# Ternary weights of a decoder kernel: which of VectorE's two clipping steps writes the bf16 tile

## The chip, the cores and the metric

The kernel runs on the eight cores of one Trainium2 chip. Each core computes the same program on its own share of the data and no core waits for another, so the time that counts is the device time of the slowest core, in microseconds. Each core has five engines with queues of their own: TensorE (PE, matrix products into PSUM), VectorE (DVE), ScalarE (ACT), GpSimd (POOL) and SyncE (SP, which here issues the DMA transfers). An engine works through its own queue in order; it waits for others through semaphores.

## The reference

Two decoder layers act on x of shape (4, 512, 512) in fp32. Layer 0 is a causal attention, a cross attention with a context, and a gated MLP of width 2048 whose hidden values are thinned 2 of 4. Layer 1 is a latent attention, a state-space scan, and an MLP of width 1408 whose weights are rounded to three values. The change touches only how those ternary weights are made:

```python
def _weight_quant(w):
    scale = 1.0 / jnp.clip(jnp.mean(jnp.abs(w)), 1e-05, None)
    wq = jnp.clip(jnp.round(w * scale), -1.0, 1.0) / scale
    return w + jax.lax.stop_gradient(wq - w)

h = jax.nn.silu(_bitlinear(x, w1)) * _bitlinear(x, w2)
return _bitlinear(h, w3)
```

## The kernel before, in words

Each core takes 256 of the 512 positions of one batch. The stages run one after the other, with a barrier between them: context and scan inputs, attention of layer 0 with the cross attention, the gated MLP of layer 0 (`stage_ffn0`), latent down projections, latent attention beside the scan, and the last stage with the ternary MLP.

The ternary weights of the last stage are made much earlier, inside `stage_ffn0`, beside the work of the layer-0 MLP. Three weight matrices of 128 x 5632 are cut into 24 chunks of 128 x 704 fp32 values. A chunk q goes this way, over four buffers each of `traw` (fp32, printed as ternary_raw) and `tq` (bf16, printed as ternary_quant):

- SyncE loads it (line 892), once the buffer's old chunk q-4 is quantised.
- ScalarE multiplies by one over the mean and adds the constant MAGIC = 12582912.0, in place (line 1005). At that size an fp32 number has no fraction left, so the sum is rounded to a whole number. It signals `t_scaled`.
- VectorE, first step (line 1089): subtract MAGIC and take the minimum with 1, in place in fp32. It signals `t_step`.
- VectorE, second step (line 1093): take the maximum with -1, read from fp32 and written to the bf16 tile. Ahead of it stands the wait for the store of chunk q-4, which read the same bf16 buffer. It signals `t_quant`.
- SyncE stores the bf16 tile to DRAM (line 897), from where the last stage reads it.

`stage_ffn0` works through the hidden width in 16 pieces (n = 0 to 15), four to a group c. Nothing plans the order: it is written out in the code of each engine.

- **TensorE** makes gate and up products of piece n, 24 matmuls (ffn_g, ffn_u; printed as line 106 to 108, the helper's), then waits for VectorE before piece n+2, since there are two PSUM banks of each: `pe.wait_ge(s["h"], n - 1)`. After the four pieces of group c it makes the down product of group c-1, 48 matmuls (ffn_o); these need VectorE's ffn_hh (line 112, a helper's line).
- **ScalarE** rounds the weights to their high part (lines 960 and 967), makes the silu (line 999, ffn_sg), and scales the ternary chunks of the piece.
- **VectorE**, for piece n: the steps of the 2-of-4 selection of the previous group (compare line 1025, ranks 1034 and 1041, select 1048), the gate product ffn_h (line 1110), part of a softplus for the scan (1062 to 1074, ffn_series), then the ternary chunks of the piece. Of these there are 2, 2, 2, 2 in the first four pieces, then 0, 1, 1, 2, then 1, 1, 2, 2, and 1, 1, 2, 2.
- **GpSimd** subtracts the high parts of the weights (printed as line 112, ffn_wgu and ffn_wd) and prepares scan inputs (931 to 938).
- **SyncE** issues all loads and stores of the stage in one queue; the store of a ternary chunk and the load of the chunk that comes four later stand next to each other, between the loads of the MLP's weights.

Of the kernel before, what the change touches and what calls it, by code (L numbers as in the profile page):

```python
# [20 lines left out]
ALU = mybir.AluOpType  # L21
# [48 lines left out]
MAGIC = 12582912.0  # L70
# [766 lines left out]
def stage_ffn0(nc, g):  # L837
    with ExitStack() as ctx:
        sb, ps, sems = tensors(nc, ctx)
        s = sems("ffn0", "wg_hi wg_lo wd_load0 wd_load1 wd_hi wd_lo gu_ps sg h a cm t1 t2 hs h_hi h_lo down o_ps x_add ln soft sum dt du input "  # L840
                         "t_load0 t_load1 t_load2 t_load3 ones t_tot t_mean t_mrec t_scaled t_step t_quant t_store0 t_store1 t_store2 t_store3")
# [15 lines left out]
        NT_BUF = 4  # L857
        traw, tq = sb("ternary_raw", [P, NT_BUF, CH]), sb("ternary_quant", [P, NT_BUF, CH], BF16)
# [22 lines left out]
        with nc.Block() as block:  # L881
# [130 lines left out]
            def _(dve):  # L1012
# [71 lines left out]

                def ternary(q):

                    raw = traw[:, q % NT_BUF]
                    dve.wait_ge(s["t_scaled"], q + 1)
                    dve.tensor_scalar(raw, raw, MAGIC, 1.0, ALU.subtract, ALU.min).then_inc(s["t_step"], 1)
                    dve.wait_ge(s["t_step"], q + 1)  # L1090
                    if q >= NT_BUF:
                        dve.wait_ge(t_store[q % NT_BUF], 16 * (q // NT_BUF))
                    dve.tensor_scalar(tq[:, q % NT_BUF], raw, -1.0, None, ALU.max).then_inc(s["t_quant"], 1)  # L1093

                dve.memset(magic[:], MAGIC)
                dve.memset(ones[:], 1.0).then_inc(s["ones"], 1)
# [5 lines left out]
                for c in range(C0):  # L1102
                    for j in range(M):
                        if c:
                            for step in beside[j]:
                                step(c - 1)
                        dve.wait_ge(s["sg"], M * c + j + 1)
                        if c >= 2:
                            dve.wait_ge(s["h_lo"], c - 1)
                        dve.tensor_tensor(h[:, c % 2, j], sg[:, j % 2], up[j % 2][:], ALU.mult).then_inc(s["h"], 1)  # L1110
                        if c and j == 2:
                            h_lo(c - 1)
                        softplus(c, j)
                        for q in chunks(M * c + j):
                            ternary(q)
# [1205 lines left out]
```

## Time and profile before

| | |
|---|---|
| median of 3 runs | 786.49 us (782.34 to 801.95) |
| the profiled execution | 786.88 us |
| its span on the slowest core, core 3 | 785.1 us (the eight: 774.2 to 785.1) |
| busy in that span: TensorE / VectorE / GpSimd / ScalarE | 631.7 / 572.6 / 440.8 / 409.9 us |
| VectorE on the ternary chunks: line 1093, line 1089 | 29.4 us and 18.4 us, 24 instructions each |

Slices of the page, 40 of 19.6 us each; `stage_ffn0` lies in slices 10 to 19 (181 to about 358 us), counted from 1:

```profile
PE   4357688557959999985669899999999998998545
DVE  4993866523999898983834869687778778786666
ACT  4566655346535343415534756565665757575322
POOL 0330755312695474502513988887887978788610
PEclk9757999776867878877876999999999999999859
```

Each digit is the busy share of a slice in tenths; PEclk is the TensorE clock that was granted, in tenths of the full 2.4 GHz. A page row of a group of instructions reads: line, engine, operation, tile written and tiles read, count, then busy time in total and of one, then the idle time of the engine just before them and what ended it.

### The profile page before, as it was taken

How to read it: one execution, taken by the hardware profiler on the slowest of the kernel's cores; microseconds unless marked ns; L12 is line 12 of the kernel's file. 1: busy time of each engine (PE TensorE's matmuls, PEld its weight loads, DVE VectorE, ACT ScalarE, POOL GpSimd, SP SyncE). 2: the span in 40 equal slices, each digit the busy share in tenths (PEclk: the TensorE clock that was granted, in tenths of full speed). 3: DMA queues.
4: the chain of work that ended last, by engine and by line, in shares of the span. 5: the costliest groups of instructions: out<-in, count | busy, mean ns of one | idle time of the engine just before them, and what ended most of it. 6: DMA issues, size and time to landing. Idle time of an engine off the chain costs nothing. (4 is left out here: it accounts for less than half of the span.)

```text
span 785.1 us, 8287 instructions; the slowest of 8 cores (774.2 to 785.1 us)
## 1 busy us (share of the span) xinstructions
PE 631.7 (80%) x2610; PEld 459.6 (59%) x2610; DVE 572.6 (73%) x849; ACT 409.9 (52%) x731; POOL 440.8 (56%) x382
## 2 busy tenths in 40 slices
PE   4357688557959999985669899999999998998545
PEld 3237577436748878865555565666666565765322
DVE  4993866523999898983834869687778778786666
ACT  4566655346535343415534756565665757575322
POOL 0330755312695474502513988887887978788610
PEclk9757999776867878877876999999999999999859
DMA  9303224245763535224054323233232330300050
GB/s 260 108 8 118 74 56 130 74 127 169 240 206 92 176 124 153 79 75 114 1 104 75 89 59 77 67 79 73 68 78 73 73 78 21 86 27 17 0 221 27
DMA packets 33738, 74.15 MB, mean 94 GB/s; under 512 B 5744, under 2 KB 10992, under 8 KB 33184
## 3 DMA queue, kind: packets, MB, share of 16 engines
q1 hardware_dynamic: 33696, 73.63, 33.7%
q8 instruction: 21, 0.34, 0.2%
q14 instruction: 21, 0.17, 0.1%
HBM read 62.41 MB, written 4.92 MB: 86 GB/s over the span
## 5 line engine op out<-in xcount | busy, mean ns | idle before, releaser
L1746 DVE TENSOR_TENSOR_SCAN scan_state<-scan_da,scan_state 128x512 f32<-128x512 f32 x64 | 104.6, 1635 | 18.9 <-POOL scan_state L1564 12.3
L1564 POOL TENSOR_TENSOR scan_state<-scan_u,scan_rows_b 128x512 f32<-128x512 f32 x64 | 91.4, 1429 | 0.0
L1584 POOL TENSOR_TENSOR scan_state<-scan_state,scan_rows_c 128x256 f32<-128x256 f32 x64 | 54.5, 852 | 61.2 <-DVE scan_state L1746 61.2
L1586 POOL TENSOR_TENSOR scan_y<-scan_y,scan_state 128x256 f32<-128x256 f32 x64 | 69.1, 1080 | 5.0
L112 POOL TENSOR_TENSOR ffn_wgu<-down_raw,ffn_wgu 128x1024 fp32r<-128x1024 f32 x14 | 38.3, 2736 | 56.3 <-ACT ffn_wgu L960 56.3
L1728 DVE TENSOR_REDUCE pair_nmax<-pair_s 128x1 f32<-128x512 f32 x64 | 43.6, 681 | 35.0 <-PE pair_s L1846 35.0
L1896 PE MATMUL pair_o<-pair_pt,pair_v 128*128 128x512 f32 x128 | 57.7, 594 | 0.1
L1626 ACT ACTIVATE pair_probs<-pair_s,pair_nmax 128x512 f32<-128x512 f32 x64 | 44.0, 688 | 15.2 <-DVE pair_nmax L1728 15.2
L1622 ACT ACTIVATE scan_da<-scan_dt,scan_a_all 128x512 f32<-128x512 f32 x64 | 46.6, 730 | 1.1 <-DVE scan_state L1746 1.1
L1655 ACT COPY pair_pt<-pair_t 128x512 f32<-128x512 f32 x64 | 37.7, 588 | 12.0 <-PE pair_t L1873 12.0
L106 PE MATMUL pair_s<-pair_kn,pair_qn 128*128 128x512 f32 x64 | 32.7, 511 | 11.3 <-DVE pair_qn L1723 9.7
L1873 PE MATMUL pair_t<-ident,pair_probs 128*128 128x128 f32 x256 | 40.9, 284 | 0.0
L106 PE MATMUL ffn_g<-ffn_xt,ffn_wgu 128*128 128x512 f32 x64 | 30.1, 470 | 13.5 <-DVE ffn_h L1110 12.0
L112 POOL TENSOR_TENSOR pair_w<-pair_raw_q,pair_w 128x384 fp32r<-128x384 f32 x24 | 28.9, 1207 | 18.8 <-ACT pair_w L1424 18.8
L1873 PEld LDWEIGHTS pair_t<-ident,pair_probs 128*128 128x128 f32 x256 | 31.7, 145 | 13.3 <-issue 8.9
L1896 PEld LDWEIGHTS pair_o<-pair_pt,pair_v 128*128 128x128 f32 x128 | 24.1, 189 | 25.2 <-issue 23.0
L1631 ACT ACTIVATE pair_probs<-pair_probs,pair_prec 128x512 f32<-128x512 f32 x32 | 23.0, 723 | 28.7 <-DVE pair_prec L1732 28.7
L610 POOL TENSOR_TENSOR att_prod<-att_q,att_kv 128x512 f32<-128x512 f32 x16 | 20.3, 1289 | 25.1 <-ACT att_kv L536 18.3
L106 PE MATMUL pair_g<-latent_cq,pair_w 128*128 128x512 f32 x72 | 30.5, 423 | 4.4 <-PEq L81 3.6
L112 POOL TENSOR_TENSOR ffn_wd<-ffn_draw,ffn_wd 128x512 fp32r<-128x512 f32 x16 | 26.2, 1636 | 10.8 <-ACT ffn_wd L967 10.8
L106 PE MATMUL ffn_o<-ffn_wd,ffn_hh 128*128 128x512 f32 x64 | 28.1, 439 | 3.0 <-DVE ffn_hh L112 3.0
L1093 DVE TENSOR_SCALAR ternary_quant<-ternary_raw 128x704 bf16<-128x704 f32 x24 | 29.4, 1227 | 0.8
(364 smaller groups left out, 2037.3 us busy)
## 6 DMA issues: line engine op xcount, KB each, us to landing
down_raw<-in_ffn_w SPq DMA_DIRECT2D x24, 352.0 KB, 3.2
ternary_raw<-in_ffn_w SPq DMA_DIRECT2D x24, 352.0 KB, 4.4
down_raw<-in_ffn_w SPq DMA_DIRECT2D x16, 512.0 KB, 5.0
pair_raw_q<-in_pair_w SPq DMA_DIRECT2D x8, 576.0 KB, 3.8
wq_dram<-ternary_quant SPq DMA_DIRECT2D x24, 176.0 KB, 2.2
wq<-wq_dram SPq DMA_DIRECT2D x3, 1408.0 KB, 9.9
ffn_draw<-in_ffn_w SPq DMA_DIRECT2D x16, 256.0 KB, 4.2
pair_raw_o<-in_pair_w SPq DMA_DIRECT2D x8, 512.0 KB, 4.7
```

The lines of the kernel that those rows point to most:

```text
L106: pe.matmul(out, a[0], b[0], start=start, stop=False)
L112: return engine.tensor_tensor(out, full, hi.bitcast(F32), ALU.subtract)
L1564: pool.tensor_tensor(st[:, m % 3], g.u[:, ct], rows_b[:, n % NROW], ALU.mult).then_inc(s["dbu"], 1)
L1584: pool.tensor_tensor(own, own, rows_c[:, n % NROW], ALU.mult).then_inc(s["z"], 1)
L1586: pool.tensor_tensor(g.y[:, ct], g.y[:, ct], own, ALU.add).then_inc(s["y"], 1)
L1622: act.activation(da[:, n % 2], g.dt[:, n % CT], ACT.Exp, scale=a_all[:, n % CT, n // CT:n // CT + 1]).then_inc(s["da"], 1)
L1626: act.activation(pr_[:, q], sc[q % 2][:], ACT.Exp, bias=nmax[:, q:q + 1], accum_out=psum_[:, q:q + 1]).then_inc(s["exp"], 1)
L1655: act.copy(pt[:, :, q * P:(q + 1) * P], tb[q % 2][:].rearrange("p (k q) -> p k q", k=NP)).then_inc(s["pt_in"], 1)
L1728: dve.tensor_reduce(nmax[:, q:q + 1], sc[q % 2][:], AX_X, ALU.max, negate=True).then_inc(s["nmax"], 1)
L1746: dve.tensor_tensor_scan(st[:, n % 3], da[:, n % 2], st[:, n % 3], 0.0, ALU.mult, ALU.add).then_inc(s["scan"], 1)
L1873: turned = pe.transpose(tb[q % 2][:, k * P:(k + 1) * P], pr_[:, q, k * P:(k + 1) * P], g.ident[:])
L1896: done = pe.matmul(ob[0][:], v[:, k, u * DV:(u + 1) * DV], pt[:, k], start=k == 0, stop=k == NP - 1)
```

## The change

VectorE's two steps swap their clips and the place where the type changes. The first now subtracts MAGIC and takes the maximum with -1, reads the fp32 tile and writes the bf16 tile. The second takes the minimum with 1 on the bf16 tile, in place. The values in between are whole numbers of a few units, and the end values are -1, 0 and 1 as before. Because the first step already writes the bf16 tile, the wait for its old store stands ahead of the first step. The number and order of the instructions of every engine stay as they are.

```diff
                 def ternary(q):
 
-                    raw = traw[:, q % NT_BUF]
+                    out = tq[:, q % NT_BUF]
                     dve.wait_ge(s["t_scaled"], q + 1)
-                    dve.tensor_scalar(raw, raw, MAGIC, 1.0, ALU.subtract, ALU.min).then_inc(s["t_step"], 1)
-                    dve.wait_ge(s["t_step"], q + 1)
                     if q >= NT_BUF:
                         dve.wait_ge(t_store[q % NT_BUF], 16 * (q // NT_BUF))
-                    dve.tensor_scalar(tq[:, q % NT_BUF], raw, -1.0, None, ALU.max).then_inc(s["t_quant"], 1)
+
+                    dve.tensor_scalar(out, traw[:, q % NT_BUF], MAGIC, -1.0, ALU.subtract, ALU.max).then_inc(s["t_step"], 1)
+                    dve.wait_ge(s["t_step"], q + 1)
+                    dve.tensor_scalar(out, out, 1.0, None, ALU.min).then_inc(s["t_quant"], 1)
```

In VectorE's queue, the end of piece n = 2 with the chunks 4 and 5, the first that reuse a buffer. The names behind "waits" are those of an earlier holder of the same semaphore: ctx_a_lo is `t_scaled`, ctx_t1 is `t_step`, ctx_t3 and ctx_conv are the stores of chunks 0 and 1. Before:

```order
L1074 SCALAR_TENSOR_TENSOR ffn_series<-soft_t,ffn_series 128x512 [waits ctx_k_ps]
L1089 TENSOR_SCALAR ternary_raw<-ternary_raw 128x704 [waits ctx_a_lo]
L1093 TENSOR_SCALAR ternary_quant<-ternary_raw 128x704 [waits ctx_t3,ctx_t1]
L1089 TENSOR_SCALAR ternary_raw<-ternary_raw 128x704 [waits ctx_a_lo]
L1093 TENSOR_SCALAR ternary_quant<-ternary_raw 128x704 [waits ctx_conv,ctx_t1]
L1110 TENSOR_TENSOR ffn_h<-ffn_sg,ffn_u 128x512 [waits ctx_small_load]
```

And in the changed kernel:

```order
L1074 SCALAR_TENSOR_TENSOR ffn_series<-soft_t,ffn_series 128x512 [waits ctx_k_ps]
L1092 TENSOR_SCALAR ternary_quant<-ternary_raw 128x704 [waits ctx_t3,ctx_a_lo]
L1094 TENSOR_SCALAR ternary_quant<-ternary_quant 128x704 [waits ctx_t1]
L1092 TENSOR_SCALAR ternary_quant<-ternary_raw 128x704 [waits ctx_conv,ctx_a_lo]
L1094 TENSOR_SCALAR ternary_quant<-ternary_quant 128x704 [waits ctx_t1]
L1111 TENSOR_TENSOR ffn_h<-ffn_sg,ffn_u 128x512 [waits ctx_small_load]
```

The rows stand in the same places. The tiles differ, and the wait for the store has gone from the second step of a chunk to its first.

## Rows read from the trace of the kernel before

**Rows 1.** The page's first line: the span of the core shown, and of all.
```profile
span 785.1 us, 8287 instructions; the slowest of 8 cores (774.2 to 785.1 us)
```

**Rows 2.** Busy time of each engine by stretch of core 3; then granted clock, DMA share, GB/s.
```profile
core 3: us, PE busy (x) PEld busy (x) DVE busy (x) ACT busy (x) POOL busy (x), PEclk, DMA share, GB/s
181.00:231.00 50.00, 39.61 (x144) 32.11 (x144) 39.62 (x40) 27.52 (x33) 31.74 (x16) 0.76 0.71 226
231.00:280.00 49.00, 46.95 (x169) 38.21 (x170) 46.62 (x48) 18.12 (x22) 28.55 (x14) 0.78 0.42 136
280.00:341.00 61.00, 58.11 (x216) 47.72 (x215) 56.82 (x72) 25.41 (x30) 29.90 (x16) 0.80 0.42 128
```

**Rows 3.** TensorE's timeline: start, duration, then the idle time before it and its releaser.
```profile
231.09 0.76 PE L106 MATMUL ffn_g<-ffn_xt,ffn_wgu 128*128 128x512 f32 x1 [8.71 <-DVE ffn_h L1110]
...
279.82 0.52 PE L106 MATMUL ffn_g<-ffn_xt,ffn_wgu 128*128 128x512 f32 x1 [1.86 <-DVE ffn_h L1110]
...
341.08 0.55 PE L106 MATMUL ffn_o<-ffn_wd,ffn_hh 128*128 128x512 f32 x1 [2.97 <-DVE ffn_hh L112]
```

**Rows 4.** Instructions on the ternary tiles: shortest, median, longest ns, first and last start, form.
```profile
L1089 DVE TENSOR_SCALAR ternary_raw<-ternary_raw x24: 512/522/1611, 195.1 to 332.5; 128x704 f32<-128x704 f32 x24
L1093 DVE TENSOR_SCALAR ternary_quant<-ternary_raw x24: 526/642/2689, 195.6 to 333.0; 128x704 bf16<-128x704 f32 x24
```

**Rows 5.** The ternary stores of line 897: time to landing, then one in SyncE's timeline.
```profile
DMA to landing us min/median/max: 1.8/2.2/7.7
...
202.50 0.33 SPq L897 DMA_DIRECT2D wq_dram<-ternary_quant  x1
```

**Rows 6.** VectorE by form: busy us, mean ns of one, idle before.
```profile
L1064 DVE TENSOR_TENSOR ffn_series<-ffn_series,soft_t 128x512 f32<-128x512 f32 x4 | 2.8, 692 | 0.1
...
L1041 DVE TENSOR_TENSOR ffn_rank<-ffn_ge,ffn_rank 128x512 bf16<-128x512 bf16 x3 | 1.2, 413 | 0.0
```

**Rows 7.** VectorE's timeline to the gate product at 230.27 (stretch A).
```profile
195.64 2.69 DVE L1093 TENSOR_SCALAR ternary_quant<-ternary_raw 128x704 bf16<-128x704 f32 x1
...
205.80 0.52 DVE L1089 TENSOR_SCALAR ternary_raw<-ternary_raw 128x704 f32<-128x704 f32 x1
206.35 0.53 DVE L1093 TENSOR_SCALAR ternary_quant<-ternary_raw 128x704 bf16<-128x704 f32 x1
206.80 0.68 DVE L1110 TENSOR_TENSOR ffn_h<-ffn_sg,ffn_u 128x512 f32<-128x512 f32 x1
...
209.72 0.52 DVE L1089 TENSOR_SCALAR ternary_raw<-ternary_raw 128x704 f32<-128x704 f32 x1
...
213.39 1.01 DVE L1089 TENSOR_SCALAR ternary_raw<-ternary_raw 128x704 f32<-128x704 f32 x1
...
222.61 7.74 DVE L1034 TENSOR_TENSOR ffn_rank<-ffn_ge 128x512 bf16<-128x512 bf16 x4
230.27 0.67 DVE L1110 TENSOR_TENSOR ffn_h<-ffn_sg,ffn_u 128x512 f32<-128x512 f32 x1
230.87 0.41 DVE L1062 TENSOR_SCALAR ffn_series<-soft_t 128x512 f32<-128x512 f32 x1
```

**Rows 8.** GpSimd's timeline over the same stretch.
```profile
195.54 2.39 POOL L112 TENSOR_TENSOR ffn_wgu<-down_raw,ffn_wgu 128x1024 fp32r<-128x1024 f32 x1 [1.39 <-ACT ffn_wgu L960]
...
228.63 1.44 POOL L112 TENSOR_TENSOR ffn_wd<-ffn_draw,ffn_wd 128x512 fp32r<-128x512 f32 x1
```

**Rows 9.** ScalarE's scaling of ternary chunk 6.
```profile
212.01 0.98 ACT L1005 ACTIVATE ternary_raw<-ternary_raw,ternary_magic,ternary_mrec 128x704 f32<-128x704 f32 x1 [1.12 <-DMA ternary_raw<-in_ffn_w]
```

**Rows 10.** VectorE's timeline where the stretches B and C begin.
```profile
262.63 1.43 DVE L1034 TENSOR_TENSOR ffn_rank<-ffn_ge 128x512 bf16<-128x512 bf16 x4
266.03 0.69 DVE L1110 TENSOR_TENSOR ffn_h<-ffn_sg,ffn_u 128x512 f32<-128x512 f32 x1 [1.97 <-ACT ffn_sg L999]
...
268.25 2.60 DVE L1093 TENSOR_SCALAR ternary_quant<-ternary_raw 128x704 bf16<-128x704 f32 x1
...
307.27 0.69 DVE L1110 TENSOR_TENSOR ffn_h<-ffn_sg,ffn_u 128x512 f32<-128x512 f32 x1 [2.35 <-ACT ffn_sg L999]
```

## The prediction

> **What bounds the kernel now.** I read the page's head first. The profiled execution took 786.88 us, 1.8 us more than the span of 785.1 us of its slowest core [rows 1], and 0.4 us more than the median of 786.49 us, so a sum made against it can be read against the median as well. The cores end between 774.2 and 785.1 us: 11 us of spread, in which a few us can vanish.
>
> Then the stretches of the stage that holds the change [rows 2]. From 231 to 280 us TensorE is busy 46.95 of 49.00 us, from 280 to 341 us 58.11 of 61.00. VectorE is nearly as full, 46.62 and 56.82. So TensorE bounds the stage where nothing makes it wait, and VectorE sits close behind. VectorE's savings count only where TensorE waits for VectorE. TensorE's timeline has the places [rows 3]: 8.71 us before 231.09, 1.86 before 279.82 (both for the gate product ffn_h) and 2.97 before 341.08 (for ffn_hh).
>
> Each wait ends a stretch in which VectorE never rests; I call them by letters.
> - **A**, to the gate product at 230.27 [rows 7]: VectorE works without a gap from chunk 0's second step at 195.64 on, through chunks 0 to 7.
> - **B**, from the gate product at 266.03, which itself waited for ScalarE and so for TensorE [rows 10], to the next one at 279.00: one chunk.
> - **C**, from the gate product at 307.27, again after a wait for ScalarE, to the ffn_hh that ends the wait of 2.97 us: six chunks.
> The other nine chunks lie between 231 and 307 us where TensorE runs on without waiting. Their saving is hidden beside its matmuls and ends as idle time of VectorE.
>
> **What one chunk costs before and after.** The shortest first step takes 512 ns and the shortest second one 526 ns [rows 4]. Undisturbed, the second starts 0.55 us after the first (205.80 to 206.35) and the next instruction 0.45 us after the second (206.35 to 206.80) [rows 7]: 1.00 us for a chunk.
> - The first step now writes bf16. The old second step read fp32 and wrote bf16 at 526 ns, the old first one wrote fp32 at 512: +0.01 us.
> - The second step now reads and writes bf16. No row has a one-input VectorE instruction with bf16 on both sides. What fp32 does: 512 elements take 0.41 us, at 230.87 [rows 7], 704 take 0.512, so 0.53 ns an element and some 0.14 us fixed; 704 elements stream for 0.37 us. The ends: the stream costs nothing any more, -0.37 us; or it falls to the rate of a two-input fp32 instruction, 692 ns for 512 elements [rows 6], some 1.04 ns an element, +0.36 us. The nearest row is the two-input pair: 692 ns in fp32, 413 in bf16 at the same 512 elements [rows 6]. There bf16 halves the stream. I take the same half of 0.37 us: -0.18 us.
> - Sum: -0.17 us a chunk, 4.1 us of VectorE for 24.
> The Trainium skill, "VectorE: DVE Perf Modes", section on the perf-mode tier table, has a scalar operation on bf16 in SBUF at four elements a cycle against two for fp32, with about 150 cycles fixed; for 704 elements that gives 340 ns as an estimate, 0.19 us below the 526 ns of the row, and the sum would be 0.2 us lower by it.
>
> **The moved wait.** The store of chunk q-4 must now have landed before the first step, 0.55 us earlier than before; behind it in VectorE's queue would stand the rest of the piece and the next gate product. Stores land in 1.8 to 7.7 us, median 2.2. The tightest pair that I find is the store of chunk 1, issued at 202.50 [rows 5], and the first step of chunk 5 at 209.72 [rows 7]: 7.2 us. The longest landing met with the tightest pair gives 0.5 us, the median gives none. What covers it otherwise is the load of the same chunk, which is issued behind that store and still has ScalarE's 0.98 us behind it. I take 0, with 0.5 as the other end.
>
> **What reaches the path.**
> - A: chunks 0 to 5 could save 6 x 0.17 = 1.0 us by 213.39, but chunk 6 was scaled only at 212.01 + 0.98 = 212.99 after a wait for its load [rows 9], so 0.40 passes surely; more only as far as SyncE reloads earlier. Chunks 6 and 7 add 0.34. I take 0.75, between 0.3 and 1.4.
> - B: 0.17.
> - C: 6 x 0.17 = 1.0.
> Together 1.9 us: 786.88 - 1.9 = 785.0 us. The clock should not change it: the three waits shrink by a us at most and stay.
>
> **The port that GpSimd and VectorE share** makes this sum uncertain. A second step started at 195.64 and took 2.69 us in place of 0.53, to 198.33 [rows 7]; a GpSimd instruction ran from 195.54 to 197.93 [rows 8], and the step ended 0.40 us after it. The four rank instructions at 222.61 need 1.43 us undisturbed (that is what they take at 262.63 [rows 10]) and took 7.74 [rows 7]: GpSimd worked to 230.07 [rows 8], VectorE had its last result at 230.35. Each got in only between two GpSimd instructions. I expect the saving to come through on the mean there, since the two engines take turns and the turns get shorter, but it comes in steps.
>
> **The rivals.**
> 1. *The saving is swallowed by the turns.* If VectorE merely reaches GpSimd's next instruction earlier and waits longer, A ends when GpSimd ends (230.07) and gives 0, B too (its step of 2.60 us at 268.25 is held in the same way [rows 10]), and C gives only what comes after GpSimd's last instruction, two chunks, 0.34 us. Time 786.5 us. For it: the rank instructions ended with GpSimd. Against it: a GpSimd instruction held by a shorter step starts earlier as well. The Trainium skill, "SBUF — State Buffer", section "Who interferes with whom", has that pair of ports as a lock held for a whole instruction, also by scalar operations in the two-port modes; the trace agrees (2.69 in place of 0.53 us).
> 2. *One turn earlier.* VectorE reaches the comparisons before a GpSimd instruction that held it, and A ends one such instruction (1.4 to 2.8 us) sooner than the sum has it: 785.0 - 2.0 = 783.0 us.
> 3. *One turn later: slower.* Arriving 0.2 to 0.7 us earlier, a VectorE instruction meets a GpSimd instruction that it used to follow. It decides at A's rank instructions and at the selection in B. The price is one GpSimd instruction at A, 2.8 us at most, and one at B, 1.7: 785.0 + 4.5 = 789.5 us. For it: the turns are chaotic. Against it: a shift can as well go the other way, which is rival 2.
> 4. *The change does not do what it says*: the bf16 step takes 0.53 us as the fp32 one did. Then only the +0.01 us and the wait are left: 786.9 us. At the slow end of the price (+0.36 us), 15 chunks x 0.36 = 5.4 us more: 792.3 us. Against the slow end: the bf16 rank instructions, also in place, run at the faster rate [rows 6].
>
> **How the numbers follow.** Forecast (gain of 1.2 to 2.7 us) 0.46; swallowed 0.22; one turn earlier 0.11; one turn later 0.12; bf16 step not shorter 0.06; slow end 0.03. The predicted time is the forecast's, 785.0 us. The range reaches to rivals 2 and 3 with some 2.5 us below and 1.5 us above for the place of the median, as the runs before alone differ by 4 us between their two lower ones: 780.5 to 791.0. About 2% (15.7 us) is what a measurement of this kernel can tell from no change. To be 2% faster the change would have to save four times VectorE's whole 4.1 us; to be slower by as much it would need six more GpSimd turns on the path. Only something unseen does either: faster 0.01, within 0.96, slower 0.03.
>
> **What would show it.** In the profile after: the second step's shortest time near 0.35 us, the first's at 0.53; both lines together from 47.8 us to about 44 us busy; still as many long ones, 2 to 2.8 us, wherever GpSimd works. TensorE's idle time before the down product near 341 us shorter than 2.97 by about 1.0 us, before 279.8 by 0 to 0.2, before 231 by 0.3 to 1.4. No idle time of VectorE before its first step that a DMA ends. The prediction is wrong if the second step stays at 0.53 us, if the last wait does not shrink, or if the stage changes by more than 4 us.

## The result and the profile after

The changed kernel took 779.11 us (median of 10 runs, 777.11 to 785.61), the kernel before 782.64 us beside it (10 runs, 781.36 to 801.95). The ratio of the two is 0.9959, 95% interval 0.994 to 0.9978: 3.2 us faster, between 1.7 and 4.7. A second session, told below, gave 0.9949 (0.9929 to 0.9969), 4.0 us. Within 2% this is no change; it is clear of the noise all the same. In some executions the granted clock falls on one die or on both and the time rises to 792 us and more; the ratios leave these out. The prediction had 785.0 us with a gain of 1.9 us, and its range ended at 780.5 us. So the direction was right, the gain somewhat too small and the time below the range.

The page after, its span and the slices of TensorE, VectorE and the granted clock (core 4 is the slowest now):

```profile
span 779.2 us, 8287 instructions; the slowest of 8 cores (772.4 to 779.2 us)
...
PE   4367698557849989966669889999999898998545
...
DVE  4993966632999999974635869687878778786665
...
PEclk9756999777979999987776999999999999999859
```

VectorE's digits hardly moved. The clock's did: in the 12th to the 20th slice, where the page before reads 678788778, this one reads 799999877. That is the stage that holds the change, and it is the first thing to explain.

The two steps of core 4, as shortest, median and longest ns; then a stretch of VectorE's timeline (start, duration):

```profile
L1092 DVE TENSOR_SCALAR ternary_quant<-ternary_raw x24: 515/522/2727, 196.5 to 326.4; 128x704 bf16<-128x704 f32 x24
L1094 DVE TENSOR_SCALAR ternary_quant<-ternary_quant x24: 343/418/2493, 197.1 to 327.0; 128x704 bf16<-128x704 bf16 x24
...
207.30 0.52 DVE L1092 TENSOR_SCALAR ternary_quant<-ternary_raw 128x704 bf16<-128x704 f32 x1
207.86 0.34 DVE L1094 TENSOR_SCALAR ternary_quant<-ternary_quant 128x704 bf16<-128x704 bf16 x1
208.12 0.68 DVE L1111 TENSOR_TENSOR ffn_h<-ffn_sg,ffn_u 128x512 f32<-128x512 f32 x1
...
211.41 2.49 DVE L1094 TENSOR_SCALAR ternary_quant<-ternary_quant 128x704 bf16<-128x704 bf16 x1
```

The first step writes bf16 in 515 ns at the shortest, as the old pair's did (512 and 526 [rows 4]). The second, bf16 in and out, takes 343 ns: 183 less than the 526 it replaces. From 207.30 to 208.12 a chunk costs 0.82 us; the prediction had 1.00 before and 0.83 after. The step at 211.41 took 2.49 us: some steps are still held, as the 2.69 us one was before, beside GpSimd [rows 7, 8]. Busy time of both lines is 43.9 us (21.8 and 22.1), where the prediction had 47.8 fall to about 44.

Busy time by stretch of the same core, columns as in [rows 2]:

```profile
core 4: us, PE busy (x) PEld busy (x) DVE busy (x) ACT busy (x) POOL busy (x), PEclk, DMA share, GB/s
231.00:278.00 47.00, 42.38 (x170) 33.79 (x171) 46.59 (x50) 18.98 (x22) 28.60 (x14) 0.93 0.50 142
278.00:335.00 57.00, 51.52 (x217) 41.27 (x215) 54.92 (x72) 25.17 (x30) 28.80 (x16) 0.95 0.49 137
```

TensorE is busy 42.38 of 47.00 us where it had been busy 46.95 of 49.00 [rows 2], at a granted clock of 0.93 in place of 0.78. VectorE now fills its time almost to the end, 46.59 of 47.00. TensorE's waits say the same (start, duration, idle before and what ended it):

```profile
277.58 0.47 PE L106 MATMUL ffn_g<-ffn_xt,ffn_wgu 128*128 128x512 f32 x1 [3.47 <-DVE ffn_h L1111]
277.89 0.39 PE L107 MATMUL ffn_g<-ffn_xt,ffn_wgu 128*128 128x512 f32 x1
278.12 0.39 PE L108 MATMUL ffn_g<-ffn_xt,ffn_wgu 128*128 128x512 f32 x1
...
278.66 0.63 PE L107 MATMUL ffn_g<-ffn_xt,ffn_wgu 128*128 128x512 f32 x1
279.09 0.63 PE L108 MATMUL ffn_g<-ffn_xt,ffn_wgu 128*128 128x512 f32 x1
...
334.87 0.79 PE L106 MATMUL ffn_o<-ffn_wd,ffn_hh 128*128 128x512 f32 x1 [4.61 <-DVE ffn_hh L112]
```

The prediction said that the last two waits would shrink from 1.86 and 2.97 us [rows 3] by 0 to 0.2 and by 1.0. They are 3.47 and 4.61: they grew, and the kernel is faster. The wait before the products near 231 us, which was to shrink by 0.3 to 1.4 from 8.71, is 11.32 us on this core; over the eight cores it lies between 7.8 and 10.1 us in the profile before and between 8.4 and 11.3 here. The two rows from 277.89 are 0.23 us apart; the 0.43 us from 278.66 on were there before as well, 1.5 us after the wait of 1.86. The first pair before was 0.26 us apart:

```profile
280.18 0.43 PE L107 MATMUL ffn_g<-ffn_xt,ffn_wgu 128*128 128x512 f32 x1
280.44 0.43 PE L108 MATMUL ffn_g<-ffn_xt,ffn_wgu 128*128 128x512 f32 x1
```

TensorE did its work in less time, so it waited longer for a VectorE that had itself become only a little quicker.

### The profile page after: what moved, and what is told of

The parts are those of the page before. It is cut to its first block and busy times, and to the rows that moved or that the text cites. A ratio compares the mean times of both kernels' runs of the same rounds, so it can differ in the third digit from the quotient of the medians.

```text
span 779.2 us, 8287 instructions; the slowest of 8 cores (772.4 to 779.2 us)
## 1 busy us (share of the span) xinstructions
PE 615.4 (79%) x2610; PEld 443.1 (57%) x2610; DVE 568.6 (73%) x849; ACT 409.8 (53%) x731; POOL 440.4 (57%) x382
## 5 line engine op out<-in xcount | busy, mean ns | idle before, releaser
L106 PE MATMUL ffn_g<-ffn_xt,ffn_wgu 128*128 128x512 f32 x64 | 28.5, 445 | 19.7 <-DVE ffn_h L1111 18.3
L1656 ACT COPY pair_pt<-pair_t 128x512 f32<-128x512 f32 x64 | 37.7, 589 | 10.1 <-PE pair_t L1874 10.1
L106 PE MATMUL pair_s<-pair_kn,pair_qn 128*128 128x512 f32 x64 | 32.5, 507 | 11.4 <-DVE pair_qn L1724 9.7
L1897 PEld LDWEIGHTS pair_o<-pair_pt,pair_v 128*128 128x128 f32 x128 | 24.1, 189 | 25.2 <-issue 23.0
L106 PE MATMUL pair_g<-latent_cq,pair_w 128*128 128x512 f32 x72 | 30.8, 427 | 4.4 <-PEq L81 3.6
L106 PE MATMUL ffn_o<-ffn_wd,ffn_hh 128*128 128x512 f32 x64 | 26.1, 407 | 4.6 <-DVE ffn_hh L112 4.6
L107 PE MATMUL pair_g<-latent_cq,pair_w 128*128 128x512 f32 x72 | 29.2, 406 | 0.0
```

The source lines that it names most:

```text
L106: pe.matmul(out, a[0], b[0], start=start, stop=False)
L1656: act.copy(pt[:, :, q * P:(q + 1) * P], tb[q % 2][:].rearrange("p (k q) -> p k q", k=NP)).then_inc(s["pt_in"], 1)
L1897: done = pe.matmul(ob[0][:], v[:, k, u * DV:(u + 1) * DV], pt[:, k], start=k == 0, stop=k == NP - 1)
```

## The experiments

Two theories stood after this. **V**: the clock is a matter of the execution and not of the kernel; at the higher clock VectorE bounds the stage, and each of the 24 chunks counts. **K**: the change itself makes the chip grant more. A third, the prediction's own, was that only the 15 chunks on stretches A, B and C count.

One measure serves for all runs: the time on VectorE from one gate product to another, for each of the eight cores, with the median here. h0, h4 and so on are the gate products of piece 0, 4 and so on; hh is the first ffn_hh of the last group (339.80 us in the profile before). h0 to h4 is stretch A, h8 to h9 is B, h12 to hh is C; the two others are those where the prediction saw nothing to gain. "Clock" is the granted clock from h4 to hh. Runs 1 to 4 were taken on one chip and 5 to 8 on another, each beside the kernel before; for the first two profiles the record names no chip.

| kernel | h0-h4 (8 chunks) | h4-h8 (4) | h8-h9 (1) | h9-h12 (5) | h12-hh (6) | h4-hh | clock |
|---|---|---|---|---|---|---|---|
| before, first profile | 37.65 | 35.75 | 12.97 | 28.27 | 32.53 | 109.08 | 0.79 |
| before, again | 37.81 | 33.72 | 13.00 | 25.93 | 32.61 | 105.27 | 0.94 |
| wait moved only | 37.75 | 33.79 | 13.00 | 25.92 | 32.59 | 105.32 | 0.94 |
| after | 36.89 | 33.05 | 12.76 | 25.37 | 31.46 | 102.65 | 0.95 |
| after, again | 37.33 | 33.06 | 12.75 | 25.37 | 31.47 | 102.63 | 0.95 |
| fifteen chunks only | 36.97 | 33.79 | 12.84 | 25.93 | 31.53 | 104.02 | 0.95 |
| ScalarE rounds | 35.72 | 32.61 | 12.64 | 25.29 | 30.43 | 100.94 | 0.96 |
| one step | 33.68 | 32.64 | 12.59 | 25.24 | 30.00 | 101.16 | 0.95 |
| three steps | 39.95 | 33.91 | 12.98 | 27.37 | 33.54 | 107.75 | 0.94 |

**1. The kernel before, again.** No edit.

> The kernel before, unchanged, profiled again beside the others. Theory K (the change itself makes the chip grant TensorE a higher clock in the stage): mean granted clock again near 0.87 on most cores, 0.81 or less in the stage, matmuls of the stage 0.263 us apart. Theory V (the clock is that of the session, and at the higher clock VectorE bounds the stage, so that all 24 chunks count): clock near 0.90 here too, 0.93 and more in the stage, matmuls 0.22 us apart, and VectorE without rest from 194 to some 300 us. Time: ratio 1.00 to the kernel before by both.

Ratio 0.9996 (0.9976 to 1.0015), mean granted clock 0.894 to 0.904. Its stretches on core 0 (columns as in [rows 2]) and TensorE's waits:

```profile
231.00:278.00 47.00, 42.18 (x170) 33.54 (x170) 46.59 (x48) 17.99 (x21) 27.80 (x14) 0.94 0.53 141
278.00:338.00 60.00, 52.82 (x220) 42.39 (x219) 58.20 (x73) 25.10 (x30) 30.51 (x16) 0.96 0.53 130
...
277.39 0.77 PE L106 MATMUL ffn_g<-ffn_xt,ffn_wgu 128*128 128x512 f32 x1 [4.48 <-DVE ffn_h L1110]
...
336.39 0.80 PE L106 MATMUL ffn_o<-ffn_wd,ffn_hh 128*128 128x512 f32 x1 [5.51 <-DVE ffn_hh L112]
```

The same program as in the profile before, and a clock of 0.94 and 0.96 in the stage. Its waits are 4.48 and 5.51 us, not 1.86 and 2.97. Theory K falls. Held against this profile the waits do shrink, 4.48 to 3.47 and 5.51 to 4.61. The second wait is a poor measure, though: three of the eight cores have 3.9 us there in this profile, and all eight have 4.6 in the changed kernel. The stretch h12 to hh is the same on all cores to 0.3 us, and gives 1.15 us (forecast for C: 1.0). The first wait, 4.4 to 4.5 us on seven cores and 3.5 on all eight after, falls by 1.0 us where B's one chunk was to give 0.2 at most: the four chunks between h4 and h8 are in it, five times 0.17 is 0.85.

VectorE's gate products h4, h8, h12 and the ffn_hh, first in this run and then, without h8, in the changed kernel:

```profile
229.78 0.67 DVE L1110 TENSOR_TENSOR ffn_h<-ffn_sg,ffn_u 128x512 f32<-128x512 f32 x1
...
263.56 0.68 DVE L1110 TENSOR_TENSOR ffn_h<-ffn_sg,ffn_u 128x512 f32<-128x512 f32 x1
...
302.50 0.68 DVE L1110 TENSOR_TENSOR ffn_h<-ffn_sg,ffn_u 128x512 f32<-128x512 f32 x1
...
335.12 1.22 DVE L112 TENSOR_TENSOR ffn_hh<-ffn_h,ffn_hh 128x1024 fp32r<-128x1024 f32 x1 [1.11 <-ACT ffn_hh L981]
```

```profile
230.97 0.67 DVE L1111 TENSOR_TENSOR ffn_h<-ffn_sg,ffn_u 128x512 f32<-128x512 f32 x1
...
302.12 0.69 DVE L1111 TENSOR_TENSOR ffn_h<-ffn_sg,ffn_u 128x512 f32<-128x512 f32 x1 [0.25 <-ACT ffn_sg L999]
...
333.59 1.22 DVE L112 TENSOR_TENSOR ffn_hh<-ffn_h,ffn_hh 128x1024 fp32r<-128x1024 f32 x1 [1.11 <-ACT ffn_hh L981]
```

None of the gate products shown waited in the run of the kernel before; after, only the one at 302.12, for 0.25 us. In the first profile h8 and h12 came after waits of 1.97 and 2.35 us for ScalarE [rows 10], which waited for TensorE. From h4 to the ffn_hh it is 105.34 us here and 102.62 after, 2.72 us less for 16 chunks, 0.17 us each on the mean.

Not every stretch passes its share. From h9 to h12 VectorE's busy time falls by 0.8 us (25.66 to 24.86), the stretch by 0.56. The rest is the wait before h12, and on three cores it is longer. Core 1 of the profile after:

```profile
303.15 0.69 DVE L1111 TENSOR_TENSOR ffn_h<-ffn_sg,ffn_u 128x512 f32<-128x512 f32 x1 [1.14 <-ACT ffn_sg L999]
```

| h9 to h12 | granted clock | stretch | VectorE busy |
|---|---|---|---|
| before, first profile, three cores | 0.81 | 26.95 to 26.96 | 25.6 to 25.7 |
| before, first profile, five cores | 0.77 | 28.27 | 25.6 to 25.7 |
| after, five cores | 0.93 | 25.35 to 25.37 | 24.8 to 24.9 |
| after, three cores | 0.88 | 26.27 to 26.35 | 24.9 |

VectorE's work is the same on all cores of a kernel; the longer stretches are those with the lower clock, where VectorE ends up waiting for TensorE. With the quicker steps TensorE is again the bound just before h12, so theory V is nearly exhausted in this stretch.

**2. The changed kernel, again.** No edit.

> The changed kernel again, same chip as the others. Both theories: 0.996 of before, 3.2 us less. Clock near 0.90 by both. It gives the size against which the two parts are held.

780.63 us, ratio 0.9949 (0.9929 to 0.9969), 4.0 us less than before. The first stretches agree with the first profile after, within 0.5 us.

**3. The new steps only where the prediction saw nothing to gain.**

```diff
...
                 def ternary(q):
+                    (ternary_new if q in (8, 9, 10, 11, 13, 14, 15, 16, 17) else ternary_old)(q)
```

`ternary_old` and `ternary_new` are the two bodies of the change, kept side by side.

> The new pair of steps only for the nine chunks 8 to 11 and 13 to 17, which the prediction put beside TensorE's unbroken work; the other fifteen by the old pair. Prediction's theory (TensorE bounds the middle of the stage): 0 us. Theory V (VectorE bounds it): 9 x 0.17 = 1.5 us faster, ratio 0.998. Theory K: part of the higher clock, so clock between 0.87 and 0.90, and 0 to 1.5 us.

782.14 us, ratio 0.9973 (0.995 to 0.9997): 2.1 us faster, by which the prediction's 0 lies just outside. In the profiled execution the cores took 795 to 803 us, which is no measure of the kernel, and had different clocks side by side; its stretches are held only against cores at a like clock. Core 0, the stretch, h4 and h8:

```profile
231.00:278.00 47.00, 44.99 (x168) 36.38 (x166) 44.44 (x46) 16.56 (x20) 27.43 (x14) 0.81 0.44 140
...
229.44 0.68 DVE L1121 TENSOR_TENSOR ffn_h<-ffn_sg,ffn_u 128x512 f32<-128x512 f32 x1
...
264.71 0.69 DVE L1121 TENSOR_TENSOR ffn_h<-ffn_sg,ffn_u 128x512 f32<-128x512 f32 x1 [2.19 <-ACT ffn_sg L999]
```

Core 4 of the same execution:

```profile
231.00:278.00 47.00, 42.03 (x168) 33.42 (x168) 46.59 (x49) 17.92 (x21) 29.01 (x15) 0.92 0.57 148
...
232.02 0.68 DVE L1121 TENSOR_TENSOR ffn_h<-ffn_sg,ffn_u 128x512 f32<-128x512 f32 x1
...
265.08 0.68 DVE L1121 TENSOR_TENSOR ffn_h<-ffn_sg,ffn_u 128x512 f32<-128x512 f32 x1
```

At 0.81 h8 comes 35.27 us after h4 and had to wait 2.19 us for ScalarE, that is for TensorE. At 0.92 it comes after 33.06 us and did not wait. By stretch, for all eight cores:

| | h4-h8 | h9-h12 |
|---|---|---|
| before, first profile, clock 0.78 to 0.80 | 35.24 to 35.79 | 26.95 to 28.27 |
| this kernel, six cores at 0.78 to 0.80 | 35.27 to 35.76 | 26.95 to 28.27 |
| before again, clock 0.94 to 0.96 (median) | 33.72 | 25.93 |
| this kernel, two cores at 0.94 | 33.06, 33.09 | 25.36, 26.32 |

At the lower clock the nine chunks give nothing, as the prediction said. At the higher one the first four give 0.65 us, 0.16 each, and the other five 0.57 us on one core; on the other, at 0.88 from h9 to h12, this stretch came out 0.4 us longer, as on three cores of the profile after. VectorE's busy time from h4 to h8 is 32.6 to 32.8 us here on cores of either clock, and was 33.5 on most cores before at either: the saving is made everywhere, and at the lower clock it turns into a longer wait (before h8, 2.7 us on five of the six cores in place of 2.0). Both halves of the argument are seen in one execution.

**4. The new steps only on the fifteen chunks of A, B and C.** The same edit with `not in`.

> The new pair only for the fifteen chunks 0 to 7, 12 and 18 to 23, on the stretches A, B and C. Prediction's theory: all of the change's gain, 2 to 3.2 us, ratio 0.996. Theory V: 15 x 0.17 = 2.6 us, ratio 0.9967, so about 1.5 us short of the whole change.

781.37 us, ratio 0.9958 (0.9941 to 0.9976). The times alone do not tell 15 chunks from 24: the intervals of this run and of run 2 overlap. The stretches do. h4 to h8 and h9 to h12 are those of the kernel before to 0.07 us (33.79, 25.93), h12 to hh is that of the changed one (31.53 against 31.46), and from h4 to hh 1.4 us of the 2.6 us are missing. TensorE's last two waits:

```profile
278.06 0.47 PE L106 MATMUL ffn_g<-ffn_xt,ffn_wgu 128*128 128x512 f32 x1 [4.28 <-DVE ffn_h L1121]
...
335.95 0.50 PE L106 MATMUL ffn_o<-ffn_wd,ffn_hh 128*128 128x512 f32 x1 [4.59 <-DVE ffn_hh L112]
```

The wait before 278.06, which follows h8 and thus the unchanged chunks too, is 4.28 us, 0.2 below the 4.48 of the kernel before, which is B's one chunk; the last one is 4.59 us, as in the changed kernel.

**5. ScalarE rounds into the bf16 tile.** VectorE's second step had become cheap because both its sides are bf16. This makes the first step so as well. ScalarE adds 192 and writes the bf16 tile, in which numbers between 128 and 256 have a spacing of 1, so that the write rounds; by arithmetic, numbers very close to a half can round otherwise than before.

```diff
+WMAGIC = 192.0
...
+                            if q >= NT_BUF:
+                                act.wait_ge(t_store[q % NT_BUF], 16 * (q // NT_BUF))
-                            act.activation(traw[:, q % NT_BUF], traw[:, q % NT_BUF], ACT.Identity, bias=magic[:],
+                            act.activation(tq[:, q % NT_BUF], traw[:, q % NT_BUF], ACT.Identity, bias=magic[:],
...
-                    if q >= NT_BUF:
-                        dve.wait_ge(t_store[q % NT_BUF], 16 * (q // NT_BUF))
-
-                    dve.tensor_scalar(out, traw[:, q % NT_BUF], MAGIC, -1.0, ALU.subtract, ALU.max).then_inc(s["t_step"], 1)
+                    dve.tensor_scalar(out, out, WMAGIC, -1.0, ALU.subtract, ALU.max).then_inc(s["t_step"], 1)
...
-                dve.memset(magic[:], MAGIC)
+                dve.memset(magic[:], WMAGIC)
```

> A further step in the same direction: ScalarE adds 192 in place of 12582912 and writes the bf16 tile itself (bf16 has a spacing of 1 between 128 and 256, so the write rounds to a whole number), and both of VectorE's steps work on bf16 in place. Theory V (at the higher clock VectorE bounds the stage and each chunk counts): the first step falls from 0.52 to 0.34 us, so each chunk costs 0.17 to 0.18 us less than in the changed kernel; 16 chunks between the gate product h4 and the ffn_hh give 2.8 us, the first eight 0 to 1.4: 2.8 to 4 us below the changed kernel, 6.5 to 8 below before, ratio 0.990 to 0.992. Prediction's theory (nine chunks hidden): 1.2 to 2.6 us below the changed kernel.

776.55 us, ratio 0.9905 (0.9878 to 0.9932), 7.4 us less than before (6.7 by the medians), and 3.4 us below the changed kernel by the two ratios: the fastest complete kernel of this study. The steps on core 1, and h12 and the ffn_hh of it:

```profile
L1091 DVE TENSOR_SCALAR ternary_quant<-ternary_quant x24: 331/530/2561, 195.9 to 322.5; 128x704 bf16<-128x704 bf16 x24
L1093 DVE TENSOR_SCALAR ternary_quant<-ternary_quant x24: 343/382/2428, 196.3 to 322.9; 128x704 bf16<-128x704 bf16 x24
...
299.02 0.68 DVE L1110 TENSOR_TENSOR ffn_h<-ffn_sg,ffn_u 128x512 f32<-128x512 f32 x1
...
329.48 1.23 DVE L113 TENSOR_TENSOR ffn_hh<-ffn_h,ffn_hh 128x1024 fp32r<-128x1024 f32 x1 [1.11 <-ACT ffn_hh L982]
```

The first step is 331 ns at the shortest. From h12 to the ffn_hh it is 30.46 us against 31.46 in the changed kernel, 1.0 us for six chunks, 0.17 each. The first eight chunks give 1.2 to 1.6 us (35.72 against 36.89 and 37.33), h4 to h8 only 0.44 of 0.68. From h9 to h12 the cores differ: 24.40 us on the three where the clock is 1.00, 25.2 to 25.4 on three at 0.93, 26.43 and 26.50 on two at 0.87, with VectorE busy for 23.9 to 24.0 us on all eight. There TensorE sets the pace on five cores. Sum over the stage in the medians: 2.9 to 3.3 us below the changed kernel.

**6. One step.** The second step is gone, and with it the upper bound of 1, so this kernel no longer computes the reference.

```diff
-                    dve.tensor_scalar(out, traw[:, q % NT_BUF], MAGIC, -1.0, ALU.subtract, ALU.max).then_inc(s["t_step"], 1)
-                    dve.wait_ge(s["t_step"], q + 1)
-                    dve.tensor_scalar(out, out, 1.0, None, ALU.min).then_inc(s["t_quant"], 1)
+                    dve.tensor_scalar(out, traw[:, q % NT_BUF], MAGIC, -1.0, ALU.subtract, ALU.max).then_inc(s["t_quant"], 1)
```

> Leaves out the second step, and with it the upper bound of 1. A chunk then costs VectorE 0.45 us in place of 0.83. Theory V: 16 x 0.38 = 6.1 us less between h4 and ffn_hh than in the changed kernel, less where TensorE becomes the bound (its waits there are 0.3 + 3.5 + 4.6 us, so not before most of it is used); the first eight chunks 0 to 3 us. 5 to 9 us below the changed kernel, 770 to 776 us. Prediction's theory: 7 chunks of 16, 2.7 us.

773.96 us, ratio 0.9893 (0.9833 to 0.9952) against 0.9949 for the changed kernel, 4.4 us below it with a wide interval. By the medians the first eight chunks gave 3.2 to 3.7 us, but h4 to hh only 1.5 of the expected 6.1. From h0 to hh, where a core's two parts add up, the median is 134.3 us, 5.6 below the changed kernel (139.9), of 24 x 0.38 = 9.1. Gate products h8 and h12 on core 3:

```profile
258.68 0.69 DVE L1106 TENSOR_TENSOR ffn_h<-ffn_sg,ffn_u 128x512 f32<-128x512 f32 x1 [1.84 <-ACT ffn_sg L999]
...
296.62 0.69 DVE L1106 TENSOR_TENSOR ffn_h<-ffn_sg,ffn_u 128x512 f32<-128x512 f32 x1 [1.52 <-ACT ffn_sg L999]
```

Both waited for ScalarE again, 1.84 and 1.52 us: with this much less work on VectorE, TensorE bounds the middle of the stage even at the higher clock. So it is at h8 on three cores, where h0 to h4 took 29.6 to 30.1 us and h4 to h8 36.6. On the other five (33.6 to 34.2 and 32.5 to 32.7) h8 waited only 0.32 us, and most of the saving from h4 to h8 went elsewhere. The comparisons ahead of h8, first in the changed kernel (run 2, core 2), then here (core 1):

```profile
252.99 4.59 DVE L1025 TENSOR_TENSOR ffn_ge<-ffn_abs 128x1536 bf16<-128x1536 f32 x3
```

```profile
250.10 7.90 DVE L1025 TENSOR_TENSOR ffn_ge<-ffn_abs 128x1536 bf16<-128x1536 f32 x3
```

They start 4.1 us sooner after h4, as the step is gone and the steps left were held less, and take 3.3 us longer, with GpSimd at work from 251.29 to 257.45 beside them. VectorE's busy time from h4 to h8 falls by 0.7 us in place of the expected 1.5. About half of the saving is thus swallowed there, in the way of the prediction's first rival. Theory V holds only up to these two limits; the expectation ran past them.

**7. Three steps.** The second step is done twice.

```diff
-                    dve.wait_ge(s["t_step"], q + 1)
+                    dve.wait_ge(s["t_step"], 2 * q + 1)
+                    dve.tensor_scalar(out, out, 1.0, None, ALU.min).then_inc(s["t_step"], 1)
+                    dve.wait_ge(s["t_step"], 2 * q + 2)
                     dve.tensor_scalar(out, out, 1.0, None, ALU.min).then_inc(s["t_quant"], 1)
```

> The second step (the minimum with 1 on the bf16 tile) done twice. A step of 0.34 us after a wait for the one before costs 0.38 us. Theory V: 24 chunks, 16 x 0.38 = 6.1 us between h4 and ffn_hh, the first eight 0 to 3: 6 to 9 us above the changed kernel, so 3 to 5.5 above before, ratio 1.003 to 1.007. Prediction's theory: 15 x 0.38 = 5.7 at most, mostly the seven of B and C, 2.7.

788.71 us, ratio 1.005 (1.0032 to 1.0069): 4 us above before and some 8 above the changed kernel. The second and the third step on core 3:

```profile
L1092 DVE TENSOR_SCALAR ternary_quant<-ternary_quant x24: 343/346/2501, 198.7 to 336.4; 128x704 bf16<-128x704 bf16 x24
L1094 DVE TENSOR_SCALAR ternary_quant<-ternary_quant x24: 343/345/2431, 201.2 to 336.8; 128x704 bf16<-128x704 bf16 x24
```

Both have the shortest time that theory V used. From h4 to hh it is 5.1 us more than in the changed kernel, of 16 x 0.38 = 6.1; the first eight chunks cost 2.6 to 3.1 us more. h9 to h12 is 2.0 us longer for five chunks, which is all of it. The prediction's theory would have left h4 to h8 and h9 to h12 alone; they grew by 0.9 and 2.0 us.

**8. The wait alone.** Old steps, with the wait for the store ahead of the first.

```diff
                     dve.wait_ge(s["t_scaled"], q + 1)
+                    if q >= NT_BUF:
+                        dve.wait_ge(t_store[q % NT_BUF], 16 * (q // NT_BUF))
                     dve.tensor_scalar(raw, raw, MAGIC, 1.0, ALU.subtract, ALU.min).then_inc(s["t_step"], 1)
                     dve.wait_ge(s["t_step"], q + 1)
-                    if q >= NT_BUF:
-                        dve.wait_ge(t_store[q % NT_BUF], 16 * (q // NT_BUF))
```

> Only the wait for the store is moved ahead of the first step; both steps as before. All theories: ratio 1.000, and no idle time of VectorE before line 1089's step that a store ends. If the moved wait costs anything, the stretch from the first gate product h0 to h4 grows from 37.8 us.

782.5 us, ratio 1.0006 (0.9982 to 1.0029), and every stretch is that of the kernel before (run 1) to 0.07 us. The steps, and what the engines waited for at the fp32 tile:

```profile
L1092 DVE TENSOR_SCALAR ternary_quant<-ternary_raw x24: 526/604/2768, 196.5 to 329.9; 128x704 bf16<-128x704 f32 x24
...
L1090 DVE TENSOR_SCALAR ternary_raw<-ternary_raw x24: 510/522/2731, 196.0 to 329.4; 128x704 f32<-128x704 f32 x24
...
who waited for it (us, times):
  ACT ternary_raw L1005: 6.5, 4
```

The only waits there are ScalarE's for its loads; no step of VectorE waited for a store.

## Why the prediction was right and wrong

- **The price of the steps: right.** Forecast -0.18 us for the second, from the rule of thumb that bf16 halved the stream in a pair of two-input rows [rows 6]; measured 526 to 343 ns, -0.183. Forecast 0.83 us a chunk, measured 0.82. The 340 ns estimated from the Trainium skill, "VectorE: DVE Perf Modes", section on the perf-mode tier table, agree with the 343 ns. One end of the prediction's price is slightly off: with its own fixed 0.14 us the two-input row gives 1.08 ns an element, not 1.04, and +0.39 us, not +0.36; nothing hung on it.
- **The moved wait at nothing: right** (run 8).
- **Stretch A, 0.75 us: right.** 37.81 us became 36.89 in one profile and 37.33 in another, 0.5 to 0.9 less for eight chunks that saved VectorE 1.4. TensorE's wait behind it did not shrink visibly (7.8 to 10.1 us over the cores before, 8.4 to 11.3 in run 1, 8.4 to 12.4 in the two profiles after), as it also holds what the clock gives TensorE. Why part of the saving is lost in A was only argued (the reload of chunks, GpSimd's turns) and not taken apart.
- **B 0.17 and C 1.0: right in size.** 0.24 and 1.15 us. The sign named for C, a last wait of less than 2.97 us, did not come (4.61), because it was tied to the clock of the first profile.
- **The step that failed: "The other nine chunks lie between 231 and 307 us where TensorE runs on without waiting. Their saving is hidden beside its matmuls and ends as idle time of VectorE."** It was read from one profile, in which the granted clock of the stage was 0.78 to 0.80 on all eight cores. There it is true, as the six cores at that clock in run 3 show. With it falls "The clock should not change it": the clock decides which engine waits. But in every later profile but that of run 3, of both kernels, the stage ran at 0.92 to 0.98. There VectorE has next to no rest from h4 to h12 (0.3 us in each of the two stretches in run 1), and the nine chunks gave 0.7 and 0.6 us (h4 to h8: 33.72 to 33.05; h9 to h12: 25.93 to 25.37).
- **The gain.** By the medians of the two profiles of the kernel after: A 0.5 to 0.9, B 0.2, C 1.15, the nine chunks 1.2, together 3.1 to 3.5 us, about what was timed (3.2 and 4.0). The forecast's 1.9 lacked the 1.2 us of the nine chunks.
- **The time.** The same clock moved the base. From h4 to hh the first profile takes 109.08 us and the second profile of the same kernel 105.27, 3.8 us less; the executions took 786.88 and 783.36 us. The prediction subtracted its gain from the first and took the median of three (786.49) for a second witness; with ten runs that median is 782.64. Of the miss of 5.9 us, 3.5 to 4.2 are this and 1.2 the chunks; the rest is no more than the scatter of the runs. It is this term, the base of 786.88 us, that put the time below the range: the nine chunks alone would have given 783.8 us. The sentence that failed with it is that a sum made against the profile "can be read against the median as well", a median of three runs of which one took 801.95 us. That profile was unusual: in none of the 70 executions of this kernel whose clocks are on record beside the experiments do all eight cores lie near its 0.87, and in 63 of them the median core has 0.89 to 0.90. By its own sign the prediction was wrong here too: from h0 to the ffn_hh the stage went from 146.9 to 139.8 us between the first two profiles, more than the 4 us it allowed, and 3.8 of these 7.1 us are gone with the old program too, in run 1 (143.1).
- **The rivals.** Swallowed by turns (0.22): not in the changed kernel, where C and h4 to h8 passed their savings, although single steps still took up to 2.7 us; in run 6 a part went that way. One turn earlier or later: no stretch of the changed kernel shows it. The spread between its cores from h9 to h12 looks like such a step and is not one, as it goes with the granted clock and not with VectorE's busy time (runs 1 and 5). No dearer bf16 step, and none at the old price. None of the rivals held what came; the case that was missing was a VectorE that bounds the stage, although the page showed TensorE's clock at 6 to 8 tenths in this stage and at 9 in later ones.

What stays open is why the clock of this stage was 0.79 in the first profile and 0.95 in later ones. The same program gave both, so it isn't the change. Nor is it the chip alone, as one execution of run 3 had both on one chip; that the first profile was taken on another chip is not excluded. More the runs do not say. It is also not shown with a controlled clock that the clock decides the bound: nobody set it, and the low-clock side rests on two profiles, one of them that of run 3.

## What to carry to other kernels

Where TensorE and VectorE are both over nine tenths busy, ask what happens to the balance at the other granted clock before calling an engine's work hidden: scale TensorE's busy time by the clock and see who then waits. Here 46.95 us at 0.78 would be some 39 us at 0.94, an estimate well under VectorE's 46.62; the profile at 0.94 shows 42.18, which is under it too. A wait that grows after a change can be good news, and a wait that shrinks in a profile is measured only against a profile at the same clock. An fp32 chain on VectorE that ends in a bf16 tile is best turned to bf16 as early as the values allow: with one of two steps in bf16 a chunk cost 0.17 us less, and with both some 0.35, where VectorE set the pace (h12 to hh).

## What the runs showed of the hardware

- A one-input VectorE instruction on 128 x 704 elements took 510 to 526 ns at the shortest with fp32 on its input, whether it wrote fp32 or bf16, and 331 to 343 ns with bf16 on both sides. Writing bf16 alone gained nothing here.
- One execution had TensorE at different granted clocks on different cores in the same stage, 0.78 to 0.80 on six and 0.94 on two, and the balance of the engines differed with it. Two of one die's four cores had the higher, the other two the lower.
- In the profile after, after the wait of 3.47 us the first matmuls came 0.23 us apart as usual, and only from 278.66 on 0.43 us apart, at a granted clock of 0.50, the 1.2 GHz level (512 columns at 1.2 GHz are 0.427 us). So the lower level was granted some 1 us after the wait was over.
